# Writing the softmax shift into the score bank from ScalarE and VectorE, in place of a TensorE product

### What does this kernel compute?

```python
q = concat([q_nope, rope(q_rope)])            # 20 heads, 1024 x 256
k = concat([k_nope, rope(k_rope)])
scores = einsum('bhqd,bhkd->bhqk', q, k) * scale
scores = where(causal, scores, finfo.min)
attn = softmax(scores)                        # exp(score - row maximum) / sum
out = einsum('bhqk,bhkd->bhqd', attn, v) @ w_o
x = x + ga * out
```

### What does the change do?

In groups 1 to 4 (not in group 0), the units of query tiles 4 to 7 have no product with `shift` and none with the mask. That is 26 units of each group, 104 in all. In their place:

- a new side piece "n", once for each of these query tiles (16 in all), multiplies `ones_r` by the diagonal `shift` into a side bank, and ScalarE copies it back over `shift`, which then holds minus the row maximum in every row;
- ahead of each unit that isn't diagonal (88 in all), ScalarE copies this `shift` into the score bank;
- ahead of each diagonal unit (16 in all), VectorE writes `shift` plus mask into the score bank;
- the three products of these units add to what the bank holds, and wait for the copy instead of for the exponential before it.

The steps of the wide row maxima (query tiles 4 to 7) are also spread anew in these groups.

```diff
+SEEDED = (4, 5, 6, 7)
+def seeded(g, qt):
+    return g > 0 and qt in SEEDED
+def on_vector(u):
+    return UNITS[u][0] == UNITS[u][1]
...
-    wide_then = (0, 0, 1, 1, 2, 2, 3, 3,  4, 5, 5, 6, 6, 7, 8, 8,
-                 9, 10, 10, 11, 11, 12, 13, 13,  14, 15, 16, 17, 18, 19, 20, 21)
+    wide_then = (0, 0, 0, 1, 1, 1, 2, 2,  3, 3, 4, 4, 5, 6, 6, 7,
+                 8, 8, 9, 10, 10, 11, 12, 12,  13, 14, 14, 15, 17, 17, 18, 20)
...
+        if g > 0:
+            for qt, at in zip(SEEDED, (5, 10, 15, 23)):
+                put(g * NU + at, "n", g, qt)
...
 # ScalarE
+                elif kind == "n":
+                    dst, src = shift[:, i, :, :], b.rearrange("p (h n) -> p h n", h=HG)
...
+            def seed(n):
+                g, u = divmod(n, NU)
+                qt, kt = UNITS[u]
+                act.wait_ge(exp_done, n + 1)
+                if kt == 0:
+                    act.wait_ge(side_taken, act_pieces(SEQ["n", g, qt]))
+                nc.scalar.activation(score_bank(u), shift[:, qt, :, :], ACT.Copy).then_inc(seeded_act, 1)
...
 # at the end of step s, behind the shifts
+                g, u = divmod(s + 2 * LAG, NU)
+                if 0 < g < NG and seeded(g, UNITS[u][0]) and not on_vector(u):
+                    seed(s + 2 * LAG)
...
 # TensorE
+                elif kind == "n":
+                    pe.wait_ge(shift_done, shifts_up_to(g, i))
+                    last = nc.tensor.matmul(b, ones_r[:, :], shift[:, i, :, :], start=True, stop=True)
...
+                elif seeded(g, qt):
+                    if on_vector(u):
+                        pe.wait_ge(seeded_dve, seeds(n, True))
+                    else:
+                        pe.wait_ge(seeded_act, seeds(n, False))
                 else:
                     pe.wait_ge(exp_done, n + 1)
...
-                nc.tensor.matmul(b, k_hi[:, keys], hi[:, :, part], start=True, stop=False)
+                nc.tensor.matmul(b, k_hi[:, keys], hi[:, :, part], start=not seeded(g, qt), stop=False,
+                                 skip_group_check=seeded(g, qt))
...
-                last = nc.tensor.matmul(b, ones_r[:, :], shift[:, qt, :, :], start=False, stop=(kt < qt))
-                if kt == qt:
+                masked = kt == qt and not seeded(g, qt)
...
+                if not seeded(g, qt):
+                    last = nc.tensor.matmul(b, ones_r[:, :], shift[:, qt, :, :], start=False, stop=not masked)
+                if masked:
...
 # VectorE
+            def seed(n):
+                g, u = divmod(n, NU)
+                qt = UNITS[u][0]
+                dve.wait_ge(exp_done, n + 1)
+                dve.wait_ge(side_taken, act_pieces(SEQ["n", g, qt]))
+                V.tensor_tensor(score_bank(u).rearrange("p (h n) -> p h n", h=HG), shift[:, qt, :, :].bitcast(F32),
+                                mask_kq[:, :].unsqueeze(1).broadcast_to([P, HG, P]), ALU.add).then_inc(seeded_dve, 1)
...
 # in step s, behind the sums and the normalising, ahead of the side pieces
+                if NU <= s + 3 < NALL and on_vector((s + 3) % NU) and seeded((s + 3) // NU, UNITS[(s + 3) % NU][0]):
+                    seed(s + 3)
```

More of the change, by code:

```diff
@@ L81, in tile_end, with seeds @@
     return kind == "m" and (i + 1 == len(ROWMAX) or ROWMAX[i + 1][0] != ROWMAX[i][0])
+def seeded(g, qt):
+    return g > 0 and qt in SEEDED
+def on_vector(u):
+    return UNITS[u][0] == UNITS[u][1]
+def seeds(n, diagonal):
+    found = [m for m in range(n + 1) if seeded(m // NU, UNITS[m % NU][0]) and on_vector(m % NU) == diagonal]
+    return len(found)
 def maxima_of(qt):
@@ L135 @@
 SEQ = {piece[1:]: n for n, piece in enumerate(ORDER)}
-TAKEN_BY_ACT = ("a", "v", "gate", "mod2")
+TAKEN_BY_ACT = ("a", "v", "gate", "mod2", "n")
 def dve_pieces(seq):
@@ L146, in act_pieces, with shifts_up_to @@
     return sum(p[1] in TAKEN_BY_ACT for p in ORDER[:seq + 1])
+def shifts_up_to(g, qt):
+    seq = SEQ["m", g, maxima_of(qt)[-1]]
+    return sum(tile_end(p[1], p[3]) for p in ORDER[:seq + 1])
 def act_piece(kind, i):
@@ L343, in build @@
         score_ready = sem("score_ready")
+        seeded_act = sem("seeded_act")
+        seeded_dve = sem("seeded_dve")
         exp_done = sem("exp_done")
@@ L650, in make_shift, with take @@
                 last.then_inc(shift_done, 1)
-            def take(kind, i):
-                seq = SEQ[kind, 0, i]
+            def take(kind, g, i):
+                seq = SEQ[kind, g, i]
                 b = side_bank(seq)
@@ L695, in _ @@
                     elif kind in TAKEN_BY_ACT:
-                        take(kind, i)
+                        take(kind, g, i)
                 if s == START + HG - 1:
@@ L926, in scores @@
                     pe.wait_ge(k_lo_ready, qt * P // CH + 1)
-                if kt == 0:
-                    pe.wait_ge(shift_done, g * NT + qt + 1)
+                if kt == 0 and not seeded(g, qt):
+                    pe.wait_ge(shift_done, shifts_up_to(g, qt))
                 keys, part = slice(kt * P, (kt + 1) * P), slice(qt * P, (qt + 1) * P)
                 hi, lo = q_hi[g % 2], q_lo[g % 2]
-                nc.tensor.matmul(b, k_hi[:, keys], hi[:, :, part], start=True, stop=False)
-                nc.tensor.matmul(b, k_hi[:, keys], lo[:, :, part], start=False, stop=False)
-                nc.tensor.matmul(b, k_lo[:, keys], hi[:, :, part], start=False, stop=False)
-                last = nc.tensor.matmul(b, ones_r[:, :], shift[:, qt, :, :], start=False, stop=(kt < qt))
-                if kt == qt:
+                nc.tensor.matmul(b, k_hi[:, keys], hi[:, :, part], start=not seeded(g, qt), stop=False,
+                                 skip_group_check=seeded(g, qt))
+                nc.tensor.matmul(b, k_hi[:, keys], lo[:, :, part], start=False, stop=False,
+                                 skip_group_check=seeded(g, qt))
+                masked = kt == qt and not seeded(g, qt)
+                last = nc.tensor.matmul(b, k_lo[:, keys], hi[:, :, part], start=False,
+                                        stop=seeded(g, qt) and not masked, skip_group_check=seeded(g, qt))
+                if not seeded(g, qt):
+                    last = nc.tensor.matmul(b, ones_r[:, :], shift[:, qt, :, :], start=False, stop=not masked)
+                if masked:
                     last = nc.tensor.matmul(b, ident_bf[:, :], mask_kq[:, :].unsqueeze(1).broadcast_to([P, HG, P]),
-                                            start=False, stop=True)
+                                            start=False, stop=True, skip_group_check=seeded(g, qt))
                 last.then_inc(score_ready, 1)
@@ L955, in value_product @@
                 if g == 2 and u == 0:
-                    pe.wait_ge(side_taken, act_pieces(len(ORDER) - 1))
+                    pe.wait_ge(side_taken, act_piece("v", 7))
                 for j in range(HG):
```

### What does the profiler show before the change?

How to read it: one execution, slowest core, us unless ns; L and a number is a source line. 1 busy time by engine, 2 the same in 40 slices (tenths; PEclk the granted TensorE clock), 3 DMA queues, 4 the chain that set the end, 5 groups by cost and what they waited for, 6 DMA issues and landing times.

```text
span 437.7 us, 9547 instructions
## 1 busy us (share of the span) xinstructions
PE 398.2 (91%) x3546; PEld 298.9 (68%) x3546; DVE 352.8 (81%) x816; ACT 237.3 (54%) x515; POOL 191.3 (44%) x156
## 2 busy tenths in 40 slices
PE   2987998999999999999999999999999999999713
PEld 2865875767777777777677777767776777777501
DVE  4577786878797898977888996898997788885677
ACT  1345444567785675766575767476767233343150
POOL 2256134046774599755275616266528011111202
PEclk9998999999999999999999999999999999999955
DMA  8960000000000000000000000000000200000002
GB/s 263 262 223 1 1 0 2 1 2 0 2 2 1 1 0 3 1 1 1 1 2 1 1 2 2 1 1 2 1 1 1 97 2 1 1 0 2 1 0 96
DMA packets 6463, 10.85 MB, mean 25 GB/s; under 512 B 657, under 2 KB 4338, under 8 KB 6418
## 3 DMA queue, kind: packets, MB, share of 16 engines
q1 hardware_dynamic: 5986, 9.66, 7.3%
q10 hardware_dynamic: 432, 0.59, 0.4%
HBM read 9.20 MB, written 1.05 MB: 23 GB/s over the span
## 4 chain that ended last, share of the span: by engine, by line
PE 75%; DVE 12%; issue 6%; ACT 4%; DMA 1%; POOL 1%; ACTq 0%; DVEq 0%; POOLq 0%
PE ps L959 10%; PE ps L836 10%; PE ps L931 9%; PE ps L934 8%; PE ps L932 8%; PE ps L933 8%; PE ps L847 4%; PE ps L969 4%; PE ps L815 2%; PE ps L936 2%; PE ps L817 2%; PE ps L816 2%; DVE rec L1258 2%; DVE row_part L1189 2%; DMA wmod<-in_wmod_dram 1%
## 5 line engine op out<-in xcount | busy, mean ns | idle before, releaser
L679 ACT ACTIVATE probs<-ps 128x512 f32<-128x512 f32 x180 | 106.7, 595 | 150.1 <-PE ps L934 111.2
L480 POOL TENSOR_TENSOR swapped<-swapped,tab_sin 64x512 f32<-64x512 f32 x32 | 41.7, 1304 | 112.0 <-ACT swapped L633 111.8
L1186 DVE CUSTOM_DVE_ANT_0 ps<-ps,mask 128x128 f32<-128x128 f32 (+3 forms) x160 | 77.8, 495 | 13.7 <-PE ps L836 12.5
L836 PE MATMUL ps<-k_hi,q_hi 128*128 128x512 f32 (+2 forms) x240 | 81.9, 391 | 3.4 <-ACT swapped L633 1.6
L931 PE MATMUL ps<-q_hi,k_hi 128*128 128x512 f32 x180 | 77.6, 431 | 0.0
L934 PE MATMUL ps<-shift,ones_r 128*128 128x512 f32 x180 | 71.3, 396 | 0.0
L933 PE MATMUL ps<-q_hi,k_lo 128*128 128x512 f32 x180 | 71.1, 395 | 0.0
L932 PE MATMUL ps<-q_lo,k_hi 128*128 128x512 f32 x180 | 71.1, 395 | 0.0
L1250 DVE TENSOR_TENSOR added<-added,probs 128x512 f32<-128x512 f32 x70 | 68.9, 985 | 1.1 <-DVE added L1250 0.5
L483 POOL TENSOR_TENSOR q_full<-q_full,swapped 64x512 f32<-64x512 f32 x40 | 57.0, 1426 | 28.2 <-DVE swapped L1156 20.3
L1258 DVE RECIPROCAL rec<-ps 128x128 f32<-128x128 f32 x40 | 38.2, 956 | 27.6 <-PE ps L969 27.1
(11 more groups left out here) (164 smaller groups left out, 537.9 us busy)
## 6 DMA issues: line engine op xcount, KB each, us to landing
wqT<-in_wqT_dram SPq DMA_DIRECT2D x5, 288.0 KB, 11.9
x<-in_x_dram SPq DMA_DIRECT2D x2, 512.0 KB, 5.5
x<-in_x_dram SPq DMA_DIRECT2D x1, 1024.0 KB, 5.2
out_dram<-oT SPq DMA_DIRECT2D x4, 256.0 KB, 2.3
wkT<-in_wkT_dram SPq DMA_DIRECT2D x5, 192.0 KB, 12.2
wo<-in_wo_dram SPq DMA_DIRECT2D x1, 640.0 KB, 16.3
wmod<-in_wmod_dram ACTq DMA_DIRECT2D x1, 512.0 KB, 6.5
wgate<-in_wgate_dram SPq DMA_DIRECT2D x1, 512.0 KB, 14.4
```

What stands on the lines that cost most here:

```text
L679: nc.scalar.activation(probs[:, u % NP_, :], score_bank(u), ACT.Exp, scale=SCALE).then_inc(exp_done, 1)
L836: return nc.tensor.matmul(b[:, 0:wide], q_hi[g % 2][:, j, qt * P:(qt + 1) * P], k_hi[:, k0:k0 + wide], start=True, stop=True)
L1186: last = V.tensor_tensor_reduce(b[:, 0:w], b[:, 0:w], mask[:, CH - w:], 1.0, LOWEST, ALU.add, ALU.max, accum_out=dst)
```

### How fast was the old version?

| quantity | before |
|---|---|
| time, median of 3 runs (lowest to highest) | 440.88 us (440.65 to 444.09) |
| profiled execution: its own time, its span | 439.51 us, 437.7 us |
| TensorE matmul busy | 398.2 us, 91% |
| VectorE busy | 352.8 us, 81% |
| ScalarE busy | 237.3 us, 54% |
| GpSimd busy | 191.3 us, 44% |
| chain of waits that ended last, share of the span | TensorE 75%, VectorE 12%, issue 6%, ScalarE 4% |
| product with `shift` (line 934) | 180 instructions, 71.3 us |
| product with the mask (line 936) | 40 instructions |

### What did the forecast say?

The prediction took TensorE to bound the attention loop, with VectorE becoming the limit in groups 1 to 3 after the change. From 440.9 us it took 12 us for groups 1 to 3 and 5 for group 4: 424 us, range 411 to 437.

### What happened to the run time?

Run time went up by 10.3%.

| | before | after |
|---|---|---|
| time, median | 440.8 us | 486.3 us (485.17 to 495.54) |
| ratio to before, 95% interval | | 1.103 (1.094 to 1.111), slower |
| TensorE matmul busy, profiled execution | 398.2 us | 410.4 us |
| VectorE busy | 352.8 us | 367.2 us |
| ScalarE busy | 237.3 us | 292.9 us |

It is the page of the changed kernel: busy time by engine; then, in 40 slices of the span, tenths of TensorE's busy time and of its granted clock; then the costliest groups that matter here.

The account below looks back on a forecast made before the run.

Parts of the forecast that it names:

- the 66 us for a group: Groups 1 to 3: a group takes 66 us where 70 us of window stood, about 4 us less in each.
- It can't all come off the time: TensorE in groups 1 to 4: 41.0 us less work, about 10 us a group, only part of which shortens the time.
- In groups 1 to 3 VectorE becomes the limit: Groups 1 to 3: VectorE needs 62 to 63 us a group with 4 more writes, against some 58 for TensorE.
- the loop of exponential, copy and products on each bank: Each score bank: exponential, copy and three products (594 + 594 + 1185 ns) form a loop, so full engines leave gaps.
- a diagonal unit that waits for a VectorE: Diagonal units: they wait when VectorE runs behind, one reason for gaps; no size of its own.
- Group 4, forecast 5 us shorter: Group 4: 5 us less, since VectorE (49.40 of 60 us) and ScalarE have room there.
- The write of VectorE at 685 ns: Diagonal units: 4 more VectorE writes a group at about 685 ns, priced by the nearest 128x512 form with PSUM.
- The clock: Attention loop: TensorE's granted clock read as 1.00 before the change; no term for a lower clock after it.
- The rival: 104 units: writes sit behind other work, TensorE waits 0.5 us each, 52 against 41 us saved, 452 us; chance slower 0.09.

### Why was the prediction wrong?

Forecast was 424 us, faster; measured were 486.3 us, 10.3% slower. The step that failed is the 66 us for a group: it was added up from the engines' loads, with 3 to 4 us for all gaps, and the writes into the score bank made gaps of another size.

**Main cause.** The writes into the score bank, 88 of ScalarE and 16 of VectorE, with the waits of TensorE for them, cost 45 us: with them left out and all else kept, the kernel took 441.2 us, with them 486.3. The three products of a unit may not start before the write, and the write waits its turn on an engine that runs in order: behind swaps and shifts on ScalarE, behind additions and maxima on VectorE. With writes of 16 columns instead of 512 the time was still 470.1 us, so 16 of the 45 us are the width, and 29 the wait for the turn with what follows from it, and what a small write still takes. With the writes at earlier places in both engines' order it was 471.5 us: 15 us came back, and why not more is in part open. Per write VectorE's are the dearest: with ScalarE writing all banks, and the mask product back, the time was 468.4 us, so that VectorE's 16 cost 18 us, 1.1 us each, and ScalarE's 104 cost 27 us, 0.26 us each. With VectorE's 16 writes alone, and 88 products with `shift` back, it was 482.1 us. Some 4 of the 45 us are perhaps no cost of the writes: in the profiles the first changed group began at 133.7 us with the writes and at 129.3 without them, though the code ahead of it is the same.

**"It can't all come off the time", 41 us less on TensorE.** The term was mis-sized. I multiplied 104 products by the mean duration of 395 ns; but products overlap, and the next starts 0.235 us after the last. By starts, 104 products are 24.4 us (the 16 mask products and the 16 new n products cancel). Leaving all 120 products out of the kernel before, with nothing put in their place, is 28 us by starts and brought 17 us: 423.0 against 440.0.

**"In groups 1 to 3 VectorE becomes the limit", 66 us for a group.** That failed. From one group's first unit to the next took 82 to 84 us in the changed kernel's profile, against 68 before, and VectorE was busy less (53 of 70 us against 59). No engine became the limit by its load; the chain between engines did. The prediction named the loop of exponential, copy and products on each bank, and a diagonal unit that waits for VectorE, but its margin for them was 3 to 4 us a group, with no term for what stands ahead of a write in its engine's order. Group 4, forecast 5 us shorter, took 8 us more from its first unit to its last. There is a slip in the sum as well: it took 66 us off a window of 70 us, where by its own figure a group took 68, so that by its own terms the gain in groups 1 to 3 was 2 us each and not 4, and the sum 430 us and not 424.

**The write of VectorE at 685 ns.** It was priced by the wrong neighbour, a multiplication that reads PSUM and one tile of SBUF, which takes 673 to 693 ns in all its 40 executions. The diagonal write reads two tiles of SBUF, like the additions, whose 128x512 form takes 0.69 us in the median and up to 1.83. The write took 691 ns at the least and 1782 at the most, 1229 in the mean of 14; and with 16 columns still up to 1253. The Trainium skill, in "SBUF — State Buffer", section "Who interferes with whom", says that a VectorE instruction with two SBUF inputs contends with a GpSimd instruction that reads SBUF, and the trace agrees: of the 16 diagonal writes all seven of 1.75 to 1.78 us began while GpSimd was in such an instruction of 512 columns, and each ended 0.56 us after it; the other nine took 0.69 us.

**What the sum left out.** The n pieces, their copies and the new spread of the maxima had no term. They cost about 17 us: the change without its writes took as long as the kernel before, the kernel before without the products 17 us less. That alone eats the gain.

**The clock.** I took it to stay at 1.00. After the wait of 3.51 us for VectorE the granted clock fell to 0.50, 1.2 GHz, and products followed each other every 0.43 us instead of 0.235. In the execution of 483.4 us span the mean clock was 0.942, before 0.971 of 437.7: clock not granted in 28.0 against 12.7 us of full speed, so up to 15 us of the 46. With the writes left out the clock was 0.970, so most of this belongs to the 45 us of the writes. The Trainium skill, in "TensorE: Matmul & The Clock Gate", section "What's actually happening", says that the default is throttled and activity releases the throttle; the trace agrees, as the fall stands behind that wait.

**The rival.** That the writes sit behind other work and TensorE waits was named as the way to be slower, 0.5 us in each of 104 units, 452 us, with a chance of 0.09. The mechanism was right and was held for unlikely; its numbers were not. The waits were fewer and longer, 16 of 0.9 us behind ScalarE and 8 of 2.1 us behind VectorE, 31.5 us in all and not 52. Its credit of 41 us was too large by 24, and it had neither the 17 us of n pieces and spread nor the up to 15 us of clock. A rough sum of these, 441 + 31 + 17 + 15 - 17, gives 487 us; the waits are those of one profile of 495.5 us, and the terms may overlap, so its nearness to 486.3 is partly luck.

### What carries over to other kernels?

Price a product on a full TensorE by the distance between starts in the timeline, and a removed one by the waits that it then uncovers. Before work moves from TensorE to an engine that runs in order, look at where in that engine's order it will stand, and whether TensorE will need it sooner than the engine gets there; two banks give one step of slack, and a busy share of 54% says nothing about it. A VectorE instruction that reads two SBUF tiles is to be priced by its neighbours with two SBUF tiles, at their longest if TensorE waits for it.

### What did the runs show of the hardware?

- A product of one row by one row of 512 columns, between products of 128 rows, is dear: 88 of them had 32.2 us of idle weight load ahead of them, 0.37 us each, and took 498 ns in the median where the same product with 128 rows took 397 in the kernel before.
- A VectorE write of 128x16 with two SBUF inputs takes 178 ns in the median and up to 1253 ns. Seven of the 16 took 0.71 to 1.25 us: each began while GpSimd was in an instruction of 512 columns with two SBUF inputs, and ended 0.04 us after it. Of the writes of 512 columns the seven long ones ended 0.56 us after it. So the length is what is left of the GpSimd instruction, and up to 0.56 us more.
- The first 36 units are the same code in all kernels, yet unit 36 began at 130.2 us in the profile before and at 133.7 in that of the change, with a granted clock of 0.89 instead of 1.00 from 25 to 40 us. The profiles of five other kernels tried show the same (134.2 to 134.9 us), and those of three do not (128.7 to 129.7). What decides it stays open; it is up to 6 us of the difference between any two profiles.
